# A unit's softmax sums as columns in the second cross attention of a two-layer gated block

**Trace summary.** The page is one execution under the profiler, slowest core; times in us unless marked ns, Lnnn a source line. Parts: engine busy times, 40 slices in busy tenths (PEclk is TensorE's granted clock), DMA queues, the critical chain, the costliest instruction groups (busy, mean ns, idle before and its releaser), DMA issues. The chain is left out here.

```text
span 2866.2 us, 38650 instructions
## 1 busy us (share of the span) xinstructions
PE 2498.6 (87%) x15200; PEld 887.4 (31%) x15200; DVE 2272.5 (79%) x2854; ACT 1611.2 (56%) x1777; POOL 106.7 (4%) x189
## 2 busy tenths in 40 slices
PE   5578888888988888898999999999999999937776
PEld 4111111111111111366334333333333343322234
DVE  4899999998989993243689899998989897557538
ACT  3867777777777779622544444444444444525622
POOL 3000000000000000000100000000000000020200
PEclk8579999999999999898999999999999999968878
DMA  8400000000000001200310000000000000020000
GB/s 173 119 1 1 1 1 1 1 1 1 1 1 1 1 1 37 87 1 7 126 53 1 8 24 32 1 11 21 32 1 31 25 8 8 1 65 10 1 11 8
DMA packets 43024, 65.48 MB, mean 23 GB/s; under 512 B 10449, under 2 KB 30396, under 8 KB 41340
## 3 DMA queue, kind: packets, MB, share of 16 engines
q1 hardware_dynamic: 38924, 47.97, 5.7%
q0 software_dynamic: 2816, 14.03, 1.7%
q10 hardware_dynamic: 1104, 1.00, 0.1%
HBM read 44.41 MB, written 18.49 MB: 22 GB/s over the span
## 5 line engine op out<-in xcount | busy, mean ns | idle before, releaser
L878 ACT ACTIVATE probs<-bank 128x1024 f32<-128x1024 f32 (+1 forms) x816 | 788.8, 1021 | 233.5 <-PE bank L687 232.5
L816 DVE TENSOR_REDUCE cmax<-bank 128x1 f32<-128x493 f32 (+1 forms) x973 | 843.9, 920 | 61.7 <-PE bank L675 37.7
L1885 ACT ACTIVATE probs<-scores,pen 128x1024 f32<-128x1024 f32 (+1 forms) x408 | 454.1, 1113 | 501.4 <-PE scores L1690 494.0
L1787 DVE TENSOR_REDUCE cmax<-maxps 128x2 f32<-128x986 f32 (+1 forms) x563 | 498.0, 908 | 43.6 <-PE maxps L1670 41.8
L1806 DVE TENSOR_TENSOR sums<-sums,probs 128x1024 f32<-128x1024 f32 (+1 forms) x400 | 486.2, 1215 | 56.4 <-ACT probs L1885 54.0
L675 PE MATMUL bank<-K,Q 50*128 50x493 bf16 x1456 | 384.2, 383 | 87.6 <-DVE cmax L816 76.0
L1705 PE MATMUL scores<-probs,Vs 128*64 128x512 f32 (+1 forms) x1632 | 443.4, 622 | 0.6 <-ACT probs L1885 0.6
L699 PE MATMUL bank<-probs,V 128*9 128x512 f32 (+1 forms) x3264 | 434.0, 604 | 6.5 <-ACT Oraw L857 6.0
L687 PE MATMUL bank<-Q,K 50*128 50x512 bf16 (+1 forms) x1632 | 355.9, 386 | 9.5 <-ACT probs L878 7.4
L675 PEld LDWEIGHTS bank<-K,Q 50*128 50x128 bf16 x1456 | 94.3, 93 | 571.5 <-DVE cmax L816 548.9
L1687 PE MATMUL scores<-qH,kH 64*128 64x512 f32 x816 | 234.8, 537 | 2.7 <-DMA shift<-negmT 2.7
(11 more groups left out here) (329 smaller groups left out, 2013.9 us busy)
## 6 DMA issues: line engine op xcount, KB each, us to landing
v_dram<-probs SPq DMA_DIRECT2D x12, 768.0 KB, 3.8
K<-k_parts_dram SPq DMA_DIRECT2D x36, 200.1 KB
Vs<-v_dram POOLq DMA_DIRECT2D x3, 1664.0 KB, 6.6
Vs<-v_dram POOLq DMA_DIRECT2D x3, 1600.0 KB, 6.7
e_w<-in_L_ffn_w SPq DMA_DIRECT2D x14, 256.0 KB, 6.5
ctx_sb<-in_ctx SPq DMA_DIRECT2D x1, 2400.0 KB
ctx_sb<-in_ctx SPq DMA_DIRECT2D x12, 192.0 KB, 7.5
k_parts_dram<-k_parts SPq DMA_DIRECT2D x6, 384.0 KB, 8.5
```

The source lines that it names most:

```text
L816: nc.vector.tensor_reduce(cmax[:, u % 2, n:n + w], mp[:, bank_of(k):bank_of(k) + w, 0:MW], AX.X, ALU.max).then_inc(maxed, 1)
L878: nc.scalar.activation(probs[0:kn, T0 % 2, 2 * b:2 * b + 2, :], sp2[0:kn, n % 2, :, :], ACT.Exp, scale=scale).then_inc(probs_ready, 1)
L1787: nc.vector.tensor_reduce(cmax[:, u % 2, n:n + w], mp[:, b:b + w, 0:MW], AX.X, ALU.max).then_inc(maxed, 1)
L1885: nc.scalar.activation(probs[0:kn, T0 % PROBS, :, :], sp2[0:kn, T0 % 2, :, :], ACT.Exp, bias=T["pen"][0:kn, 1, t:t + 1], scale=scale).then ...
```

**Old kernel.**

| what | value |
|---|---|
| time, median of 3 runs | 2867.83 us (2863.87 to 2869.28) |
| time of the profiled execution | 2867.96 us |
| its span | 2866.2 us |
| TensorE busy (matmul) | 2498.6 us, 87% |
| VectorE busy | 2272.5 us, 79% |
| ScalarE busy | 1611.2 us, 56% |
| GpSimd busy | 106.7 us, 4% |
| mean granted clock | 0.93 |

**Reference program.**

```python
scale = DIM_HEAD ** (-0.5)
q = (x @ W_q).reshape(b, n, HEADS, DIM_HEAD)
k = (context @ W_k).reshape(b, j, HEADS, DIM_HEAD)
v = (context @ W_v).reshape(b, j, HEADS, DIM_HEAD)
sim = jnp.einsum('bihd,bjhd->bhij', q, k) * scale
sim = jnp.where(mask[:, None, None, :], sim, max_neg)
attn = jax.nn.softmax(sim, axis=-1)
out = jnp.einsum('bhij,bjhd->bihd', attn, v).reshape(b, n, INNER)
return out @ W_o + b_o
```

**Change tried.** For the first seven units the total is made by eight small products with a 128x128 block of `sums` as the stationary operand and one column of ones as the moving one, so that a sum lands as a column of 8 numbers on each partition. VectorE takes the reciprocal directly from that bank and writes `inverse`; the copy to `tot`, the store of the totals and the load of their turned form go, and so does the reciprocal at tile 7. `inverse` is stored to DRAM in pieces of one number (4 bytes) and read back by the two broadcasts as before. The last unit is as before.

```diff
-    INVERT_AT, NORM_AT = 7, 13
+    NORM_AT = 13
...
                 elif kind == "total":
                     last = (u + 1) * KT - 1
                     pe.wait_ge(summed, last + 1)
-                    for i in range(2):
+                    for i in range(2 if u + 1 < NU1 else 0):
+                        for q in range(4):
+                            ins = nc.tensor.matmul(mp[:, b, 4 * i + q:4 * i + q + 1], sums[:, i, q * P:(q + 1) * P], ones[:, 0:1],
+                                                   start=True, stop=True)
+                    for i in range(0 if u + 1 < NU1 else 2):
                         r = slice(HD1 * i, HD1 * i + HD1)
                         ins = nc.tensor.matmul(mp[r, b, :], ones[:], sums[:, i, :], start=True, stop=True, skip_group_check=True)
                     ins.then_inc(mscored, 1)
...
                 elif kind == "total":
+                    if u + 1 < NU1:
+                        if u >= 1:
+                            dve.wait_ge(inv_stored, 16 * u)
+                        nc.vector.reciprocal(inverse[:], mp[:, b, 0:8]).then_inc(inverted, 1)
+                        dve.wait_ge(inverted, u + 1)
+                        dve.sem_inc(maxed, 1)
+                        return
                     nc.vector.tensor_copy(tot[:], mp[:, b, :]).then_inc(maxed, 1)
-                    if u + 1 < NU1:
-                        return
                     dve.wait_ge(maxed, k + 1)
...
-                if u >= 1 and t == INVERT_AT:
-                    dve.wait_ge(tot_turned, 16 * u)
-                    nc.vector.reciprocal(inverse[:], turned[:]).then_inc(inverted, 1)
...
             def turn_over(u):
-                rows, flat = T["sums1_dram"][0], T["sums1_dram"][0].rearrange("i q -> (i q)").rearrange("(p k) -> p k", p=P)
-                back, inv = T["sums1_dram"][1].rearrange("i q -> (i q)").rearrange("(p k) -> p k", p=P), T["sums1_dram"][1]
-                sp.wait_ge(maxed, total_job[u] + 1)
+                back, inv = T["sums1_dram"].rearrange("i (b q) -> q (i b)", q=P), T["sums1_dram"]
                 if u >= 1:
-                    sp.wait_ge(inverted, u)
-                sp.dma_start(rows, tot[0:P:HD1, :]).then_inc(tot_stored, 16)
-                sp.wait_ge(tot_stored, 16 * (u + 1))
-                sp.dma_start(turned[:], flat).then_inc(tot_turned, 16)
+                    sp.wait_ge(recip, u)
                 sp.wait_ge(inverted, u + 1)
-                sp.dma_start(back, inverse[:]).then_inc(inv_stored, 16)
+                sp.dma_start(back, inverse[:], allow_slow_non_contiguous=True).then_inc(inv_stored, 16)
                 sp.wait_ge(inv_stored, 16 * (u + 1))
```

More of the change, by code:

```diff
@@ L1521, in attention1_block @@
     tot = m.sb("total1", [P, HALF])
-    turned = m.sb("total1_turned", [P, 2 * HALF // P])
     inverse = m.sb("total1_inverse", [P, 2 * HALF // P])
@@ L1549, in attention1_block @@
     recip = m.sem("a1_recip")
-    tot_stored = m.sem("a1_total_stored")
-    tot_turned = m.sem("a1_total_turned")
     inverted = m.sem("a1_inverted")
@@ L2488, in gated_blocks @@
     T["sums0_dram"] = nc.dram_tensor("sums0_dram", (NU0 - 1, GH, HALF), F32).ap()
-    T["sums1_dram"] = nc.dram_tensor("sums1_dram", (2, 2, HALF), F32).ap()
+    T["sums1_dram"] = nc.dram_tensor("sums1_dram", (2, HALF), F32).ap()
     T["o1_dram"] = nc.dram_tensor("o1_dram", (P, PR1, N), F32).ap()
```

**Estimate beforehand.** TensorE and VectorE were taken as nearly balanced, TensorE tighter. TensorE's 6 us more, arriving whole where it paces, and 2 us in all where VectorE does, mixed to about +3 us: 2871 us, range 2864 to 2880.

**After the run.** The kernel now needs 0.64% more time.

The kernel became slower: 2886.02 us (median of 4 runs, 2885.58 to 2889.42) against 2866.01 us for the kernel before, run beside it. The ratio is 1.0064, 95% interval 1.0042 to 1.0086, or 12 to 25 us, 18 in the middle. The prediction was 2871 us with a range of 2864 to 2880; the time lies outside it.

A forecast was written before the change was run, and what follows sets the result against it.

The forecast's parts named there:

- 16 loads at 0.11 us, 1.8 us, 0.9 more per unit: On TensorE at each total, eight FP32 products need 16 loads 0.11 us apart: 1.8 us against 0.91, 6 us in all.
- The attention runs at 1.00 in these stretches: In the second cross attention the granted clock is 1.00, so loads were priced at 0.11 us apart.
- VectorE has 0.5 to 0.7 us less per unit: Copy and tile 7 reciprocal go, small reciprocal and semaphore drain come: 0.5 to 0.7 us less, 3.5 to 5 in all.
- A mix of both paces gives about +3 us: TensorE pacing some stretches (6 us in all) and VectorE others (2 us in all) gives about +3 us, within 0.2%.
- where TensorE sets the pace, 6 us arrive: Where TensorE is the pacing engine, its 0.9 us more per unit arrives at the end, 6 us in all.
- A unit takes about 115 us: In the second cross attention a unit of 51 tiles takes about 115 us, TensorE busy for some 112.
- the 20.2 and 17.3 us over eight units: TensorE's waits for VectorE at the transposition of the maxima, its longest stop in a unit: 20.2 and 17.3 us.
- The transfers are off the path: The 4-byte scattered store of the inverses fits between the sums at 1601.6 and the scaling at 1635.2.
- the bound of 11: Even 11 us for the 4-byte scatter, eight times the pieces of one landing in 1.4 us, would fit before the scaling.
- The way to "slower" that was named: TensorE paces everything after the sums and loads take 0.15 us, 1.5 us more per unit: 2878 us; slower given 0.33.

**Why the prediction was wrong.**

The main cause of the slowdown is TensorE's clock. The eight products move one column each, and during or right behind them the granted clock fell from 1.00 to 0.50 (2.4 to 1.2 GHz) at all seven totals, at the first for about 3.4 us. Over all seven, 15.4 us of full clock were missing. With the same products moving 128 columns of ones instead of one, the clock stayed at 1.00 at all seven (so it did with 64 columns), and the kernel was 0.15% slower than before instead of 0.64%: 14 of the 18 us, with an uncertainty of 7. The smaller cause is that TensorE spends about 1 us more on each total, and that arrives whole.

Point by point:

- **"16 loads at 0.11 us, 1.8 us, 0.9 more per unit": right at the full clock.** The products took 1.87 us where the old ones took 0.91; at three of the seven totals the clock fell while they ran, and they took 2.04 to 3.01. The loads' 0.21 us elsewhere in the kernel had been seen at a granted clock of 0.50, and going by the loads that ran at 1.00 was the right step. The Trainium skill, "TensorE: Matmul & The Clock Gate", section "LDWEIGHTS (loading the stationary operand)", makes the time of a load depend on its columns and not on its rows, 128 columns about 107 ns; the 16 loads in 1.86 us, 116 ns each, are near that.
- **"The attention runs at 1.00 in these stretches": the step that failed.** The clock was taken as a property of the stretch, read from the kernel before, while the change put 1.87 us of a new kind of work there. The price of the products was right and the price of what they do to everything behind them was left out: at the first total the weighing went from 0.96 to 1.69 us, and over 9 us from each total 15.4 us of full-clock time were missing in all seven together. The reading itself was also too smooth. The windows it came from leave out the falls that were there: in the kernel before the clock was 0.50 from 1728.9 to 1732.3, behind TensorE's stop at the transposition of the maxima, and the first window read began at 1735. The section "Part 1: The HAM clock gate" of the page of the Trainium skill named above says that activity releases the throttle and that the ratio is either one half or full; the trace agrees with its two levels (0.50 and 1.00). The prediction had used the lower level only to explain a slow load elsewhere, not as a risk of the new code.
- **"VectorE has 0.5 to 0.7 us less per unit": a little high.** A copy (0.69 us) and a reciprocal at tile 7 (0.20) went; a reciprocal from the bank (0.21) and 0.21 us of idle time behind it, for the wait on its own semaphore, came: 0.47 us.
- **"A mix of both paces gives about +3 us": too small, a second step that failed.** It let VectorE's saving cancel part of TensorE's extra time. At a steady clock TensorE's extra time arrives whole and VectorE's saving is worth nothing that shows. From the seventh total to the last one, at a clock of 1.00, the kernel before takes 108.1 us and the variant with 128 columns 109.3, 1.1 more, where its products take 1.07 us more. With the 0.69 us copy put back on VectorE it is 109.3 as well, and with the one-column products in two lots around a weighing, which gives VectorE the sums 1 us later, 109.2. So the prediction's own case "where TensorE sets the pace, 6 us arrive" was the one that held: 7 x 0.96 = 6.7 us. The kernel with 128 columns was 4.3 us (1.4 to 7.5) over before, which does not tell 3 from 7.
- **"A unit takes about 115 us": misread.** 115 us was the length of the windows; from total to total it is 124 to 140 us, 133 in the mean. No term of the sum uses it. And the 20.2 and 17.3 us over eight units are one stop, seen once from the weight loads and once from the products.
- **"The transfers are off the path": right.** The store in 4-byte pieces landed in 9.4 us, under the bound of 11; a store in 32-byte pieces (2.3 us) made the kernel no faster (0.78% over before).
- **The way to "slower" that was named, loads at 0.15 us at a steady clock, did not happen**; 2878 us would also have been too little.

The sum can be checked within the traces. "Missing" is the time at the lower clock times one half, between the first and the seventh total: at the totals, and at the stops at the transposition of the maxima, which every kernel has. "Rest" is what is over before once the missing time of each kernel is taken off.

| kernel | first to seventh total | over before | missing at the totals | missing at the transposition | rest | seventh to last total, clock |
|---|---|---|---|---|---|---|
| before | 1600.5 to 2399.7, 799.2 us | | 0 | 8.5 | | 108.1 us, 1.00 |
| products of one column (the change) | 1600.6 to 2417.1, 816.5 us | 17.3 | 12.0 | 8.5 | 5.3 | 112.3 us, 0.97 |
| products of 128 columns | 1600.0 to 2404.5, 804.6 us | 5.4 | 0 | 6.8 | 7.1 | 109.3 us, 1.00 |
| products of 64 columns | 1600.1 to 2409.8, 809.7 us | 10.5 | 0 | 13.7 | 5.3 | 109.2 us, 1.00 |
| 128 columns, with the copy put back | 1604.9 to 2416.2, 811.3 us | 12.1 | 0 | 15.4 | 5.2 | 109.3 us, 1.00 |
| one column, in two lots around a weighing | 1606.3 to 2421.3, 815.0 us | 15.8 | 6.8 | 12.0 | 5.5 | 109.2 us, 1.00 |
| one column, the store in 32-byte pieces | 1604.0 to 2427.4, 823.4 us | 24.2 | 15.4 | 13.6 | 3.7 | 112.3 us, 0.97 |

Less the clock, every variant costs 4 to 7 us over these six units, around the 6 x 0.96 = 5.8 us that TensorE's longer products account for, with the copy or without it. The other differences, of up to about 20 us, are as large as what the falls of the clock took. The runs without a trace agree: the span times the mean granted clock is 2664 us for the kernel before (mean of 18 runs; 2663 in another 9), 2671 for the change and 2671 to 2673 for each of the five variants. The rest of the change's 18 us, in the profiled executions, is 0.1 us ahead of the first total, 4.1 in the seventh unit and 3.6 us less behind the last total, where the change does nothing.

These are single traces, and how often the clock falls at the transposition differs between kernels that do the same work there. Why it does is not shown.

**What to carry to other kernels.**

When a change turns wide products into many with few moving columns, price the work behind them too: look at the granted clock in windows of a few microseconds after such a stretch, since TensorE's busy time stayed full here while it ran at half speed. Where the stationary load sets the pace anyway, moving more columns is nearly free (0.11 us for 128 times the columns over eight products) and kept the clock up. When a variant's time is to be read as the price of one instruction, first take off what the clock cost everywhere in the stretch: the copy on VectorE looked like 7 us and cost under 0.05 us in each of the four units where the clock ran alike with it and without it. And an engine that is busy for 85% to 97% of the time and makes the other wait elsewhere can still have slack at the place that is changed.

**What the runs showed of the hardware that was not expected.**

- Eight FP32 products with 128x128 stationary and one moving column, 1.87 us on end between dense work, were met by a fall of the granted clock to 0.50 at seven totals of seven; in two lots of about 1 us with a weighing between them, at two of seven; with 64 or 128 columns moved, at none.
- TensorE's stop of 1.6 to 2.7 us at the transposition of the maxima was followed by a fall to 0.50 for 3.4 or 6.8 us at some of the first seven units and not at others: at five of seven stops in the kernel before, at four with 128 columns, at six with 128 columns and the copy. Over all seven traces it began between 1.0 us before the stop's end and 1.8 us after it.
- The fall at a total comes at different moments: 0.56 us after the start of the products at the second total, and well behind them at the fourth. There the products end at 2017.63, the weighing behind them is still at full speed, and the score products slow down only from about 2019.2 (0.65 us for the bf16 pair instead of 0.39):

```profile
2017.63 1.08 PE L1706 MATMUL scores<-probs,Vs 128*64 128x512 f32 x4
...
2019.23 0.63 PE L1688 MATMUL scores<-qL,kH 64*128 64x512 f32 x2
2019.66 0.65 PE L1691 MATMUL scores<-shift,ones 64*128 64x512 bf16 x2
```
- A transfer of 4 KB from 128 partitions to DRAM took 9.4 us in 4-byte pieces and 1.4 to 2.3 us in 32-byte pieces.
